# Attention of a transformer layer: the order of two stages, and the PSUM buffers that each of them uses

**Profiler page.** One profiled execution on the slowest core, in us unless ns is written; L12 is line 12 of the kernel. 1 busy time (PEld: TensorE's weight loads), 2 busy tenths in 40 slices (PEclk: granted clock), 3 DMA queues, 4 the chain that ended last, 5 costly groups with the idle time before them and its releaser, 6 DMA issues.

```text
span 6833.5 us, 69640 instructions; the slowest of 8 cores (6723.1 to 6833.5 us)
## 1 busy us (share of the span) xinstructions
PE 5648.5 (83%) x24976; PEld 2291.3 (34%) x24976; DVE 1942.1 (28%) x3867; ACT 1520.6 (22%) x2454; POOL 8.8 (0%) x20
## 2 busy tenths in 40 slices
PE   3576767676676766999999999999899999999997
PEld 1221212222221212344443444443444443444443
DVE  2434252423324251122222222222222222222222
ACT  3122313232232314312202211211202211211220
POOL 0000000000000000000000000000000000000000
PEclk9665656565565655999988899988899998999998
DMA  2000000000000000344434444434544444444444
GB/s 79 7 4 4 7 1 7 1 7 4 4 4 4 4 1 18 94 136 142 154 108 133 138 129 145 137 122 127 169 132 142 148 134 129 132 139 145 136 148 148
DMA packets 162590, 583.60 MB, mean 85 GB/s; under 512 B 18754, under 2 KB 18882, under 8 KB 162258
## 3 DMA queue, kind: packets, MB, share of 16 engines
q1 hardware_dynamic: 159954, 570.76, 26.8%
q0 software_dynamic: 2304, 8.39, 0.3%
HBM read 570.69 MB, written 8.39 MB: 85 GB/s over the span
## 4 chain that ended last, share of the span: by engine, by line
PE 65%; DMA 11%; DVE 11%; issue 7%; ACT 5%; DVEq 1%; SPq 0%; ACTq 0%; POOL 0%; POOLq 0%
PE pg L219 64%; DMA stg<-w 10%; DVE mqparts L477 5%; ACT attnT L232 4%; DVE w2bf L212 1%; DVE aot L577 1%; DVE mqbf L490 1%; DVE cols L574 1%; DVE cols L485 1%; DVEq L93 1%; DVE w1bf L212 1%; DMA y<-fout 0%; PE pg L501 0%; PE pg L225 0%; ACT xsq L232 0%
## 5 line engine op out<-in xcount | busy, mean ns | idle before, releaser
L219 PE MATMUL pg<-xnT,w1bf 128*128 128x512 bf16 x8192 | 1860.0, 391 | 178.4 <-DVE w1bf L212 174.6
L219 PE MATMUL pg<-h_sb,w2bf 128*128 128x512 bf16 x8192 | 1899.5, 397 | 21.2 <-DVE ysc L803 21.1
L232 ACT ACTIVATE h_sb<-pg,b1r_sb 128x512 bf16<-128x512 f32 x1024 | 703.6, 687 | 2490.1 <-PE pg L219 2490.0
L219 PEld LDWEIGHTS pg<-xnT,w1bf 128*128 128x128 bf16 x8192 | 819.4, 100 | 1216.5 <-issue 342.5
L219 PEld LDWEIGHTS pg<-h_sb,w2bf 128*128 128x128 bf16 x8192 | 827.0, 101 | 1089.8 <-issue 430.7
L477 DVE TENSOR_REDUCE mqparts<-pg 128x1 f32<-128x512 f32 x1024 | 664.0, 687 | 547.6 <-PE pg L219 541.2
L212 DVE CAST w1bf<-stg 128x1024 bf16<-128x1024 f32 x512 | 355.1, 694 | 1391.5 <-DMA stg<-w 1391.5
L219 PE MATMUL pg<-kh,qh 64*128 64x512 bf16 x1024 | 576.8, 589 | 177.4 <-DVE mqparts L477 161.1
L232 ACT ACTIVATE attnT<-pg 128x512 bf16<-128x512 f32 x1024 | 566.6, 594 | 652.5 <-PE pg L219 626.0
L219 PE MATMUL pg<-qh,kh 65*128 65x512 bf16 x1024 | 512.1, 536 | 191.5 <-ACT attnT L232 165.4
L212 DVE CAST w2bf<-stg 128x1024 bf16<-128x1024 f32 x512 | 355.3, 694 | 1026.4 <-DMA stg<-w 1026.4
(11 more groups left out here) (66 smaller groups left out, 916.2 us busy)
## 6 DMA issues: line engine op xcount, KB each, us to landing
stg<-w SPq DMA_DIRECT2D x1024, 512.0 KB, 4.1
xring<-x SPq DMA_DIRECT2D x16, 512.0 KB, 3.4
stg<-wqk SPq DMA_DIRECT2D x32, 256.0 KB, 2.8
fxr<-x SPq DMA_DIRECT2D x16, 512.0 KB, 5.6
y<-fout POOLq DMA_DIRECT2D x16, 512.0 KB, 5.0
stg<-wv SPq DMA_DIRECT2D x8, 512.0 KB, 4.5
stg<-proj SPq DMA_DIRECT2D x8, 512.0 KB, 4.7
b1r_sb<-b1r SPq DMA_DIRECT2D x1, 128.0 KB
```

What stands on the lines that cost most here:

```text
L219: e.matmul(o, l, r, start=s, stop=t),
L232: e.activation(o, i, f, bias=bi, scale=sc, accum_out=a),
```

**Starting point.**

- time, median of 2 runs (lowest, highest): 6893.79 us (6784.51, 7003.07)
- profiled execution: its time, its span: 6835.03 us, 6833.5 us
- cores in it, shortest and longest span: 6723.1 us, 6833.5 us
- busy over the span: PE, DVE, ACT: 83%, 28%, 22%
- stretch 600 to 2400 us (attention), granted PE clock: 0.59 to 0.60
- stretch 2800 to 6833 us (experts), granted PE clock: 0.93
- exp of one 128x512 score tile, ACT, x1024: 594 ns mean
- ACT copy of 1024 columns (`qh<-pg` 1x1024, `aoutT<-pg` 128x1024): 1006 ns, 1024 ns mean
- `reduce_max` of one 128x512 score tile, DVE, x1024: 687 ns mean
- projection matmuls of the first head pair, between 240 and 290 us, PE busy: 31.6 us

**Reference program.**

```python
xn = layernorm(x)                                   # x: (8, 2048, 1024)
q, k, v = split_heads(xn @ qkv_w.T + qkv_b)         # 16 heads of 64
attn = softmax(q @ k.T / sqrt(64))                  # per head, 2048 x 2048
a = merge_heads(attn @ v) @ proj_w.T + proj_b
h = gelu(xn @ w1[e] + b1[e])                        # e = 0..7, 1024 -> 4096
f = sum_e comb[:, e] * (h @ w2[e] + b2[e])          # comb: top-2 softmax of the gate
return x + a + f
```

**Change tried.** Three parts. The chunks of stage A take their PSUM halves from six in turn (both halves of pages 0 and 1, the first halves of pages 2 and 3). Chunk p2 puts two score tiles into one whole page and takes their exponential with one ACT instruction over 1024 columns, with pages 0 and 1 in turn. And stage A of a head pair is emitted as a whole, then its stage B, then stage A of the next pair.

```diff
@@ -422,6 +422,7 @@
     def stageA(hp):
         ring = hp % 2
         chunks = []
+        ASLOTS = [(0, 0), (0, 1), (1, 0), (1, 1), (2, 0), (3, 0)]
         st = {"qk_tok": [], "mq_evs": [[], []], "aqn": 0}
 
         def qkv_chunk(h01, iq, u, n4):
@@ -431,7 +432,7 @@
                 if n4 == 0:
                     st[("w", u)] = stream([wqk_free[u % 3]], wqkbf[u % 3][:, :],
                                           d_wqk[u])
-                page, hh = 0, st["aqn"] % 2
+                page, hh = ASLOTS[st["aqn"] % 6]
                 st["aqn"] += 1
                 deps = tmax(st[("w", u)], ln_all, pdeps(page, hh))
                 tk = None
@@ -519,27 +520,30 @@
         ring = hp % 2
         chunks = []
         st = {"p2n": 0}
-        P2SLOTS = [(1, 0), (1, 1)]
-
         def p2_chunk(qc, h01):
             def go():
                 b_ = 2 * ring + h01
                 exp_toks = []
-                for kt in range(16):
-                    page, hh = P2SLOTS[st["p2n"] % 2]
+                for ktp in range(8):
+                    page = st["p2n"] % 2
                     st["p2n"] += 1
-                    deps = tmax(aug_tok[b_], attnT_free[h01], pdeps(page, hh))
-                    tk = mm(deps,
-                            half(page, hh)[:, 0:QC],
-                            kh[b_][0:65, kt * 128:(kt + 1) * 128],
-                            qh[b_][0:65, qc * QC:(qc + 1) * QC],
-                            start=True, stop=True, inc=True)
-                    aug_free[b_] = tk
-                    ev = act([tk],
-                             attnT[h01][:, kt * QC:(kt + 1) * QC],
-                             half(page, hh)[:, 0:QC], AF.Exp,
+                    tks = []
+                    for j in range(2):
+                        kt = 2 * ktp + j
+                        deps = tmax(aug_tok[b_], attnT_free[h01],
+                                    pdeps(page, j))
+                        tks.append(mm(deps,
+                                      half(page, j)[:, 0:QC],
+                                      kh[b_][0:65, kt * 128:(kt + 1) * 128],
+                                      qh[b_][0:65, qc * QC:(qc + 1) * QC],
+                                      start=True, stop=True, inc=True))
+                    aug_free[b_] = tks[-1]
+                    ev = act(tks,
+                             attnT[h01][:, 2 * ktp * QC:(2 * ktp + 2) * QC],
+                             pg[page][:, :], AF.Exp,
                              scale=1.0 / 8.0)
-                    pread(page, hh, ev)
+                    pread(page, 0, ev)
+                    pread(page, 1, ev)
                     exp_toks.append(ev)
                 st[("exp", qc, h01)] = tmax(*exp_toks)
             return go
@@ -610,21 +614,11 @@
         return chunks
 
     avl = [None]
-    for c in stageA(0):
-        c()
     for hp in range(8):
-        B = stageB(hp)
-        A = stageA(hp + 1) if hp + 1 < 8 else []
-        na, nb = len(A), len(B)
-        ai = 0
-        for bi, cb_ in enumerate(B):
-            while ai * nb < na * (bi + 1) - 1e-9 and ai < na:
-                A[ai]()
-                ai += 1
-            cb_()
-        while ai < na:
-            A[ai]()
-            ai += 1
+        for c in stageA(hp):
+            c()
+        for c in stageB(hp):
+            c()
     av_last = avl[0]
     aoutT_ready = tmax(*aoutT_tok.values())
```

**Effect.** Change in run time: -3.0%.

The changed kernel takes 0.9701 of the time of before, with a 95% interval of 0.9646 to 0.9756: it is 3.0% faster.

The account below looks back on a forecast made before the run. In attention no engine is full: PE's in-order queue waits for PSUM halves. Seven periods give 91 us, first stage A 11, last stage B 12, about 114; 6785 leads to 6670, given as 6690 us with scatter, range 6610 to 6830.

Parts of the forecast that it names:

- A period of about 303 us per head pair before: Attention before the change: a head pair has 944 PE instructions, so its period is about 303 us.
- Eight reductions at 0.645 us each: Stage A with six halves: eight reductions at 0.645 us each, within 7.07 us for a chunk of maxima.
- Transposes and stage changes add about 6 us: Attention after the change: transposes and stage changes add about 6 us to a head pair's period of 290 us.
- From the lower time of before, 6785 us: Whole kernel: the gain is taken from 6785 us, leading to 6670, given as 6690 for scatter of executions.
- The interleaving hides little: Attention before the change: interleaving hides little, as a chunk of maxima takes 7.78 us, its transposes holding PE throughout.
- With pages an exp every 1.17 us; scores and exps 10.4 us: Stage B: two pages give a 1024-column exp every 1.17 us, so scores and exps take 10.4 instead of 11.88 us.
- The strongest way to a slower end: Attention: chunks gain nothing from pages and the clock stays low, 336 us a pair instead of 303, about 7015 us.

**Why the prediction was wrong.**

The main cause of the gain is the number of PSUM halves that PE can fill while its reader works. With two halves, PE and its reader waited for each other at every pair of tiles; with six, DVE takes the eight maxima of a chunk without a stop, and with two pages for the exps ACT stops for 0.34 us at every 2048 columns instead of every 1024. Setting only stage A back to two halves cost 126 us of the attention stretch (2374.9 us against 2248.8), setting only the exps back to two halves and 512 columns cost 127 us (2375.8), and the new order alone, on the kernel before, made it 28 us longer (2499.1 against 2471.0). In stage B it is the places and not the wider instruction: with 512-column exps, four halves instead of two took the stretch from 2375.8 to 2172.1 us, and 1024-column exps from the old two halves made it 2775.1. A faster clock is not the cause either: the granted clock over the stretch was 0.58 before and 0.56 after (core 6). The prediction named this mechanism and had the direction; it gave 114 us, 1.7%, and thought a change within 2% likeliest. The attention stretch shrank by 218 us on core 1, and the kernel became 3.0% faster (ratio 0.9646 to 0.9756). Point by point:

**"A period of about 303 us per head pair before": this step failed.** It was worked out from 933 instructions of PE in a window of 300 us, of 944 in a head pair. From the start of the first stage B to that of the last, 418.60 to 2571.43 us on core 1, seven periods take 307.5 us each. Just ahead of it stand two chunks of projections that belong to the second pair:

```profile
413.78 4.88 PE L219 MATMUL pg<-xnT,wqkbf 128*64 128x512 bf16 x16
418.60 0.60 PE L219 MATMUL pg<-qh,kh 65*128 65x512 bf16 x2
```

With these 4.8 us a period is 308.2 us. Instructions are not spread evenly over a period: five windows of 300 us, from 600 to 2100 us on this core, hold 921 to 936 of them, so such a count is off by per cents of a period, and the gain sought was of that size. Seven times 5.2 us is 36 us of the missing gain.

**"Eight reductions at 0.645 us each": this step failed too.** Two in a row took 1.29 us, and the prediction halved that. But one alone takes about 0.69 us and each that follows without a pause only adds 0.60: eight took 4.88 us, not 5.16. With that a chunk of maxima takes 6.79 us where 7.07 was said (7.78 before), which is 36 us over 128 chunks.

**"Transposes and stage changes add about 6 us" per pair: a little too much.** The transposes took 2.3 us, the change from maxima to scores added 0.9, and the wait between the last matmuls with `v` and the transposes 1.0. Together with the shorter maxima (4.5 us a pair) and the shorter blocks of stage B (16.46 us where 16.8 were said, 2.7 us a pair) the period came to 281.5 us (396.49 to 2367.09 us on core 1, seven periods), where 290 were said.

**The sum, then.** Seven periods gave 7 x (308.2 - 281.5) = 187 us where 91 were said; the first stage A gave 15 us instead of 11 (166.6 us less the 4.8 of the next pair, to 146.4), the last stage B 15 instead of 12 (147.2 to 131.9). That makes 217 of the 218 us. Of the 104 us that the forecast of 114 lacked, 36 are the period before, 36 the maxima, 22 the 64 blocks of stage B and the remaining 10 the transposes and stage changes. All of it came from terms whose errors are small beside a period and large beside its change.

**"From the lower time of before, 6785 us": too high a start.** It was the lower of two executions. Later ones of the same kernel went down to 6724.43 us, so the 6690 us began about 60 us too high before any gain was counted.

**"The interleaving hides little": right.** Each engine's queue is in order and a chunk of maxima ends with transposes that hold PE until DVE is done, so a chunk of exps behind it can't start sooner. With the old order put back on the changed kernel the stretch was 2259.1 us, 10 us more. The order has effects, but they mostly cancel. The time of PE's rows, from the start of one to that of the next, summed over the stretch (us, core 3 of each run; a wait counts with the row ahead of it; "order alone" is the kernel before with the new order, "old order put back" the changed kernel with the old one):

```
                                      before   after   order alone   old order put back
projections                            342.9   289.5       290.0           370.9
maxima with their small transposes    1001.3   878.6      1006.1           874.2
scores and exps                        705.3   645.6       767.7           595.6
matmuls with v                         396.5   419.2       419.3           405.0
transposes                              25.0    15.9        15.9            13.5
```

By the order alone, projections in one run gain 53 us and the transposes 9; the granted clock over the rows of the projections is 0.91, where it was 0.67. The scores and exps lose 62 us: the matmuls with `v` now come straight behind them and wait 54.2 us in all for the last exps, where they waited 6.7, and the granted clock over these rows is 0.50, where it was 0.61, since some of them ran at the high level behind projections. The matmuls with `v` lose 23 us, with a granted clock of 0.50 instead of 0.68: 6.4 us a block, where half of those that followed projections took 5 to 5.5. The maxima lose 5, and the sum is the 28 us.

**"With pages an exp every 1.17 us; scores and exps 10.4 us": right in size, though the words leave open why.** Measured were 1.14 and 10.05 us. It isn't the wide instruction. With 512-column exps from four halves the stretch was 2172.1 us, 77 us shorter than the changed kernel, and with 1024-column exps from a single page it was 2775.1 us. The rows show what decides. Call the time from one reading of a place to its next the turn of the place, and the step of the reader what each further instruction adds when it does not wait.

- A page with a wide exp has a turn of 2.28 us (with all wide exps from one page, 1491.97 to 1494.25 us), and ACT's step is 1.94 - 1.02 = 0.92 us. One page is 0.92 us of work and two are 1.84; both leave ACT waiting.
- A half with a narrow exp has a turn of 1.43 us (from two halves, 1308.13 to 1309.56 us) and a step of 0.49. Two halves are 0.98 us of work and leave ACT waiting, four are 1.96 and don't.
- In stage A a half has a turn of 1.53 us (from two halves, 1188.03 to 1189.56 us) and DVE's step is 0.60. Two halves are 1.20 us of work and leave DVE waiting, six are 3.60 and don't.

By these numbers three halves, 1.47 and 1.80 us, would just do for narrow exps and in stage A; that is an estimate, and no run here tried it. The Trainium skill says under "Perfetto Trace Analysis", section "Matmuls", that independent groups of matmuls should rotate through different PSUM banks so that evacuating one overlaps the next; this case agrees, and shows that two places were too few: with six instead of two a chunk of maxima fell from 7.78 to 6.79 us.

**The strongest way to a slower end**, no gain from the pages and a low clock throughout, did not come. Of its half about the clock, the part on stage B did: it ran at a granted clock of 0.50, but its scores had 0.61 before, so they had run at the low level for most of their time already. The projections ran at 0.91 and took 36.2 us a pair, where that case had 60.

**What to carry to other kernels.**

Where one engine fills PSUM and another empties it, and the trace shows both idle for some tenths of a microsecond at every tile or pair of tiles, count the places between them before touching the order or the width of the instructions: here six places instead of two gave 126 us in stage A and two pages with wide exps 127 us in stage B, four halves with the narrow exps kept gave 204 us there, and the new order cost 28 us alone and gave 10 with the rest. There are enough places when their number times the step of the reader is more than the turn of one place; this held in all six cases measured here (one and two pages, two and four halves in stage B, two and six in stage A). And read what a wait is worth from the engine that sets the pace: PE's idle time in stage A was the same before and after, only in another row. Size a dense run by one instruction plus the increments of the others, taken from a row with many of them, not by dividing a row with two. Take a period from two equal points of the trace, never from a count in a window.

**What the runs showed of the hardware that was not expected.**

Two ACT instructions over 512 columns are hardly dearer than one over 1024 if they follow each other without a wait: sixteen narrow exps took 7.95 us, so each after the first (0.594 us alone) added (7.95 - 0.594) / 15 = 0.49 us, 0.98 for 1024 columns, while a wide one takes 1.02 us alone and adds 0.92 behind another (1.94 us for two). The Trainium skill, "ScalarE: Activation LUTs", section "What ACT_TABLE_LOAD costs", says that back-to-back ACTIVATEs overlap by about 93 ns; the sixteen narrow exps have 0.594 - 0.490 = 0.104 us.

DVE's maxima over 512 columns of PSUM overlap as well: 0.69 us for one, 4.88 us for eight, so 0.60 for each further one.
